# Causal attention with a linear adapter: mask products in row groups, merged first query loads, later loads and another order of the first stage

**Profile.** One profiled execution on the slowest core, in us unless ns is written; L12 is line 12 of the kernel. 1 busy time (PEld: TensorE's weight loads), 2 busy tenths in 40 slices (PEclk: granted clock), 3 DMA queues, 4 the chain that ended last, 5 costly groups with the idle time before them and its releaser, 6 DMA issues.

```text
span 1610.0 us, 37822 instructions
## 1 busy us (share of the span) xinstructions
PE 1510.7 (94%) x14546; PEld 524.7 (33%) x14546; DVE 1382.8 (86%) x1693; ACT 1244.0 (77%) x2496; POOL 125.2 (8%) x197
## 2 busy tenths in 40 slices
PE   5986999999999999999999999999999999999987
PEld 3543323533322222232222233222322223333322
DVE  6534899889999999999999989999899999998731
ACT  4531587348898989988898888898888898888674
POOL 0001101210000000000000000000000000000122
PEclk9987999999999999999999999999999999999997
DMA  4876100210000000010000000000000000100000
GB/s 130 183 160 134 48 12 20 79 58 27 7 2 7 2 7 2 7 33 2 7 2 7 7 28 7 7 7 2 19 20 7 7 3 10 33 8 7 28 5 24
DMA packets 50748, 46.76 MB, mean 29 GB/s; under 512 B 8326, under 2 KB 50184, under 8 KB 50568
## 3 DMA queue, kind: packets, MB, share of 16 engines
q1 hardware_dynamic: 49338, 43.22, 11.0%
q10 hardware_dynamic: 1234, 1.13, 0.2%
HBM read 27.28 MB, written 16.78 MB: 27 GB/s over the span
## 4 chain that ended last, share of the span: by engine, by line
PE 77%; DVE 6%; ACT 4%; issue 3%; POOL 0%; POOLq 0%; ACTq 0%; DVEq 0%
PE acc L1031 32%; PE s L976 19%; PE s L998 18%; DVE maxes L1138 5%; ACT probs L1072 4%; PE s L980 3%; PE s L1012 2%; PE s L988 2%; PE s L1014 1%; PE s L1004 1%; DVE mrows L1170 0%; DVE o_t L1176 0%; POOL probs L1109 0%; DVE negmax L1159 0%; DVE late L1145 0%
## 5 line engine op out<-in xcount | busy, mean ns | idle before, releaser
L1072 ACT ACTIVATE probs<-s 128x512 f32<-128x512 f32 (+3 forms) x2304 | 1168.5, 559 | 201.6 <-PE s L998 149.5
L1138 DVE TENSOR_REDUCE maxes<-s 128x2 f32<-128x1024 f32 (+3 forms) x1152 | 1228.1, 1126 | 71.4 <-PE s L980 43.5
L1031 PE MATMUL acc<-probs,v_sb 128*17 128x256 f32 (+2 forms) x8704 | 661.7, 383 | 1.0 <-POOL probs L1109 0.4
L998 PE MATMUL s<-q_st,k_st 50*128 50x512 f16 (+3 forms) x2304 | 430.8, 370 | 37.2 <-ACT probs L1072 34.8
L976 PE MATMUL s<-k_st,q_st 48*128 48x512 f16 (+3 forms) x2304 | 428.4, 369 | 27.2 <-DVE acc L1189 15.6
L976 PEld LDWEIGHTS s<-k_st,q_st 48*128 48x128 f16 x2304 | 116.7, 93 | 410.4 <-issue 402.7
L1031 PEld LDWEIGHTS acc<-probs,v_sb 128*17 128x17 f32 x8704 | 153.2, 96 | 254.7 <-issue 202.5
L998 PEld LDWEIGHTS s<-q_st,k_st 50*128 50x128 f16 x2304 | 111.2, 93 | 271.3 <-ACT probs L1072 232.3
L1109 POOL TENSOR_SCALAR_AFFINE_SELECT probs<-probs 128x512 f32<-128x512 f32 x128 | 81.3, 635 | 991.7 <-ACT probs L1072 991.7
L980 PE MATMUL s<-mask,ident_b 128*128 128x128 bf16 x512 | 73.6, 226 | 0.0
L832 PE MATMUL qk_ps<-late,wqkv 128*128 128x512 f32 x128 | 61.4, 632 | 9.1 <-DVE stage L787 9.1
(11 more groups left out here) (81 smaller groups left out, 345.0 us busy)
## 6 DMA issues: line engine op xcount, KB each, us to landing
qk_parts<-stage SPq DMA_DIRECT2D x32, 256.0 KB, 2.8
k_st<-qk_parts SPq DMA_DIRECT2D x48, 128.0 KB, 5.3
q_st<-qk_parts SPq DMA_DIRECT2D x192, 32.0 KB
x_sb<-in_x SPq DMA_DIRECT2D x8, 512.0 KB, 7.5
x_again<-in_x SPq DMA_DIRECT2D x32, 128.0 KB, 2.2
rest_scratch<-feed SPq DMA_DIRECT2D x32, 128.0 KB, 1.7
late<-rest_scratch SPq DMA_DIRECT2D x8, 512.0 KB, 3.9
out<-late SPq DMA_DIRECT2D x32, 128.0 KB, 1.7
```

Of the source, the lines that this page charges most:

```text
L998: mm(s2[:, (b + par) % SCORE_BANKS, q0:CH], k_at(SM, par, 2 * g + r, kc * CH + i * P, P), q_at(SM, par, n, r, q0, CH - q0), start=True, st ...
L1031: last = mm(acc[32 * j:32 * j + VW, a:b], v_sb[:, kc * NT + i, g * J + j, :], probs[:, mu % PROBS, j, a:b], start=(pos == 0 and a == q0), ...
L1072: nc.scalar.activation(probs[:, mu % PROBS, j, q0:CH], s2[:, b % SCORE_BANKS, q0:CH], ACT.Exp, scale=scale).then_inc(drained, 1)
L1138: v.tensor_reduce(out=dst, in_=s1[:, slot:slot + 2, 0:n], axis=AX.X, op=ALU.max).then_inc(s1_read, 1)
```

**Old kernel.**

- time before, median of 3: 1606.76 us (1606.22 to 1606.9)
- profiled execution: 1611.77 us, span 1610.0 us
- granted PE clock, mean: 0.978
- PE busy: 1510.7 us (94%)
- DVE busy: 1382.8 us (86%)
- ACT busy: 1244.0 us (77%)
- chain that ended last: PE 77%, DVE 6%, ACT 4%, issue 3%
- mask products (L980): 512, 73.6 us, mean 226 ns

**Reference program.**

```python
xn = _layernorm(x)
qkv = xn @ w_qkv                        # 256 -> 3 * 256, 16 heads of 16
scores = einsum('bhqd,bhkd->bhqk', q, k) / sqrt(16)
scores = where(causal, scores, -inf)
out = einsum('bhqk,bhkd->bhqd', softmax(scores), v) @ w_out
losses = (m2 @ inv_var.T - 2 * m1 @ (mu * inv_var).T + sum(mu * mu * inv_var)) / 256   # m1, m2: means over the rows
e = argmin(losses)                      # one expert of 8
y = (relu(xn @ down_W[e] + down_b[e]) @ up_W[e] + up_b[e]) @ conv_W[e].T + conv_b[e]
return x + out + (xn @ base_W.T + base_b) + y
```

**Modification.**

- The mask of a diagonal unit: instead of one product of 128 rows for each head, two products of 64 rows for each head, both in that head's own row half. The identity and the mask lie in SBUF by halves, and twice.
- The queries of chunk 2 and of chunk 7 come in 6 loads for all four groups of a chunk (`load_first_q`), instead of 24.
- Keys and queries of chunk 7 are loaded at the start of the attention's SP program, behind the first four loads of x; the first block only waits until they are stored.
- In the first block the next chunk's transposes, its copies, its layer norm and the choice of the expert come between the second and the third projection unit of a chunk, instead of ahead of the first.
- The planning model counts 200 ns for a mask instead of 150, so the order of the attention's work is made anew.

```diff
@@ -61,6 +61,15 @@
 REST_SLOTS = 2
 
 
+def queries_in(m):
+
+    return m // Q_SLOTS * Q_USE
+
+
+def maxima_in(m):
+    return queries_in(m) + DMA * 2
+
+
 def pair_chunk(p):
     return ORDER[2 * p][0]
 
@@ -105,7 +114,7 @@
     score_latency = 165
     score_column = 0.417
     row = 17
-    mask = 150
+    mask = 200
     weigh_switch = 80
     weigh_start = 130
     exp_start, exp_column, exp_least = 121, 0.85, 220
@@ -445,10 +454,12 @@
         self.on = self.late[:, 0:ON_PLACES * CH].rearrange("p (s t) -> p s t", t=CH)
         self.rest = self.late[:, ON_PLACES * CH:ON_PLACES * CH + REST_SLOTS * NT * C]\
             .rearrange("p (s t n) -> p s t n", t=NT, n=C)
-        self.ident_b = sb("ident_b", [P, P], BF16)
-        self.mask = sb("mask", [P, P], BF16)
+
+        self.ident_b = sb("ident_b", [P, 2, P], BF16)
+        self.mask = sb("mask", [P, 2, P], BF16)
         self.cexp = sb("cexp", [P, 1])
         self.k_in = [ctx.enter_context(nc.semaphore(f"k_in{c}")) for c in range(NCH)]
+        self.first_in = [ctx.enter_context(nc.semaphore(f"first_in{s}")) for s in range(Q_SLOTS // NG)]
         self.q_in = [ctx.enter_context(nc.semaphore(f"q_in{s}")) for s in range(Q_SLOTS)]
         self.sel_in = ctx.enter_context(nc.semaphore("sel_in"))
         self.const_in = ctx.enter_context(nc.semaphore("const_in"))
@@ -479,6 +490,17 @@
             row = par * HALF + r * D
             sp.dma_start(kept.q_st[row:row + D, slot, :, :],
                          src.rearrange("(h two d) t -> two d h t", two=2, d=D)[par]).then_inc(kept.q_in[slot], DMA)
+
+
+def load_first_q(sp, kept, parts_d, i):
+
+    qc = ORDER[i * NG][0]
+    for par in range(2):
+        for r, part in enumerate(Q_PARTS):
+            src = parts_d[part * C:(part + 1) * C, qc * CH:(qc + 1) * CH]
+            row = par * HALF + r * D
+            sp.dma_start(kept.q_st[row:row + D, i * NG:(i + 1) * NG, :, :].rearrange("p s r t -> p (s r) t"),
+                         src.rearrange("(h two d) t -> two d h t", two=2, d=D)[par]).then_inc(kept.first_in[i], DMA)
 
 
 def layernorm_projections(nc, io, scratch, kept):
@@ -601,14 +623,9 @@
                              io["conv_W"][bass.ds(expert * P, P), :]).then_inc(expert_in, DMA)
                 sp.dma_start(brow[R:R + 1, :], io["conv_b"][bass.ds(expert, 1), :]).then_inc(expert_in, DMA)
 
-            def load_parts(c):
-
+            def parts_written(c):
                 for u in range(4):
                     sp.wait_ge(parts_out[u], DMA * (c + 1))
-                load_k(sp, kept, parts_d, c)
-                for n in range(Q_SLOTS):
-                    if ORDER[n][0] == c:
-                        load_q(sp, kept, parts_d, n)
 
             for c in range(3):
                 load_x(c)
@@ -617,7 +634,7 @@
                 if c + 3 < NCH:
                     load_x(c + 3)
                 for u in range(4):
-                    if c == NCH - 1 and u == 0:
+                    if c == NCH - 1 and u == 2:
                         load_expert()
                     sp.wait_ge(lo_ready, c * 4 + u + 1)
                     sp.dma_start(
@@ -625,13 +642,18 @@
                         .rearrange("(s n) t -> n s t", s=2)[(u % 2) * P:(u % 2 + 1) * P],
                         stage[:, u, :, :]).then_inc(parts_out[u], DMA)
                 if c == 1:
-                    sp.dma_start(kept.ident_b[:, :], io["identity_b"]).then_inc(kept.const_in, DMA)
-                    sp.dma_start(kept.mask[:, :], io["mask"]).then_inc(kept.const_in, DMA)
+                    sp.dma_start(kept.ident_b[:, :, :].rearrange("p i n -> p (i n)"), io["identity_b"]).then_inc(kept.const_in, DMA)
+                    sp.dma_start(kept.mask[:, :, :].rearrange("p i n -> p (i n)"), io["mask"]).then_inc(kept.const_in, DMA)
                     sp.dma_start(kept.w_out[:, :, :], io["w_out"].rearrange("(g p) n -> p g n", p=P))\
                       .then_inc(kept.const_in, DMA)
                 if c:
-                    load_parts(c - 1)
-            load_parts(NCH - 1)
+                    parts_written(c - 1)
+                    load_k(sp, kept, parts_d, c - 1)
+                    for i in range(Q_SLOTS // NG):
+                        if ORDER[i * NG][0] == c - 1:
+                            load_first_q(sp, kept, parts_d, i)
+
+            parts_written(NCH - 1)
 
         @block.scalar
         def _(act):
@@ -665,14 +687,15 @@
             root(0)
             act.wait_ge(total_ready, 1)
             nc.scalar.activation(norm[:, :], total[:, :], ACT.Sqrt).then_inc(norm_ready, 1)
+            take_transposed(0)
             root(1)
-            take_transposed(0)
             for c in range(NCH):
-                if c + 2 < NCH:
-                    root(c + 2)
-                if c + 1 < NCH:
-                    take_transposed(c + 1)
                 for u in range(4):
+                    if u == 2:
+                        if c + 1 < NCH:
+                            take_transposed(c + 1)
+                        if c + 2 < NCH:
+                            root(c + 2)
                     act.wait_ge(qk_ready, c * 4 + u + 1)
                     wait(act, parts_out[u], c * DMA)
                     nc.scalar.activation(stage[:, u, 0, :], qk_ps[:, u % 2, :], ACT.Copy).then_inc(hi_ready, 1)
@@ -769,20 +792,21 @@
             link(v.tensor_tensor(mmiv[:, :, :], miv[:, :, :], muT[:, :, :], ALU.mult))
 
             for c in range(NCH):
-                if c + 2 < NCH:
-                    layernorm(c + 2)
                 if c == NCH - 1:
                     dve.wait_ge(tp_squared, 2 * NCH)
                     link(v.tensor_reduce(out=m1s[:, :], in_=sum1[:, :, :], axis=AX.X, op=ALU.add))
                     link(v.tensor_reduce(out=m2s[:, :], in_=sum2[:, :, :], axis=AX.X, op=ALU.add))
                     link(v.tensor_scalar(m1[:, :], m1s[:, :], 1.0 / T, None, ALU.mult))
                     v.tensor_scalar(m2[:, :], m2s[:, :], 1.0 / T, None, ALU.mult).then_inc(mean_ready, 1)
-                    dve.wait_ge(loss_ready, 1)
-                    link(v.tensor_scalar(nloss[:, :], tp[0:1, 0, 0:E], -1.0 / C, None, ALU.mult))
-                    link(v.max(best[:, :], nloss[:, :]))
-                    v.max_index(index[:, :], best[:, :], nloss[:, :]).then_inc(index_ready, 1)
                 for u in range(4):
                     n = c * 4 + u
+                    if u == 2 and c + 2 < NCH:
+                        layernorm(c + 2)
+                    if u == 2 and c == NCH - 1:
+                        dve.wait_ge(loss_ready, 1)
+                        link(v.tensor_scalar(nloss[:, :], tp[0:1, 0, 0:E], -1.0 / C, None, ALU.mult))
+                        link(v.max(best[:, :], nloss[:, :]))
+                        v.max_index(index[:, :], best[:, :], nloss[:, :]).then_inc(index_ready, 1)
                     dve.wait_ge(hi_ready, n + 1)
                     v.tensor_tensor(stage[:, u, 1, :], qk_ps[:, u % 2, :], stage[:, u, 0, :],
                                     ALU.subtract).then_inc(lo_ready, 1)
@@ -821,12 +845,13 @@
             transpose(0)
             pe.wait_ge(w_scaled, 1)
             for c in range(NCH):
-                if c + 1 < NCH:
-                    transpose(c + 1)
-                else:
-                    choose()
                 pe.wait_ge(tp_copied, c * 2 + 2)
                 for u in range(4):
+                    if u == 2:
+                        if c + 1 < NCH:
+                            transpose(c + 1)
+                        else:
+                            choose()
                     wait(pe, lo_ready, c * 4 + u - 1)
                     for h in range(2):
                         last = mm(qk_ps[:, u % 2, :], wqkv[:, h, u * P:(u + 1) * P],
@@ -937,6 +962,10 @@
 
             for f in range(FEEDS):
                 load_x_again(f)
+            load_k(sp, kept, parts_d, NCH - 1)
+            for i in range(Q_SLOTS // NG):
+                if ORDER[i * NG][0] == NCH - 1:
+                    load_first_q(sp, kept, parts_d, i)
             for k, u in enumerate(UNITS):
                 for _, c, t in PLAN.feeds_at.get(k, ()):
                     f = c * FT + t
@@ -969,15 +998,21 @@
                 slot = 2 * (k % 2)
                 n = P * (t + 1) if kc is None else CH
                 at = (qc if kc is None else kc) * CH
-                pe.wait_ge(q_in[m % Q_SLOTS], m // Q_SLOTS * Q_USE + Q_LOAD)
+                if m < Q_SLOTS:
+                    pe.wait_ge(kept.first_in[m // NG], Q_LOAD)
+                else:
+                    pe.wait_ge(q_in[m % Q_SLOTS], queries_in(m))
                 pe.wait_ge(k_in[at // CH], DMA * 6)
                 wait(pe, s1_read, k - UNIT_SLOTS + 1)
                 for par in range(2):
                     last = mm(s1[:, slot + par, 0:n], q_at(SK, par, m, r, t * P, P),
                               k_at(SK, par, 2 * g + r, at, n), start=True, stop=kc is not None)
                 if kc is None:
-                    for par in range(2):
```

(19 more changed lines are left out.)

**Effect.** New time over old: 0.9749, so faster.

The changed kernel takes 1567.43 us, the median of 4 runs (1563.05 to 1573.27), against 1606.83 us of the kernel before beside it: 39.4 us less, a ratio of 0.9749 with a 95% interval of 0.9714 to 0.9785.

What follows compares the result with a forecast made beforehand. It took PE's waits in the first stage and at the border, and mask products on PE with DVE nearly solid, as limits: 9 + 12.5 + 1 + 4 = 26.5 us off 1606.8, so 1580 us, range 1569 to 1592.

Steps and rivals of the forecast that it cites:

- a shorter wait in the first stage: Chunk 2's query loads fill SP's queue ahead of staging stores; six loads remove most of PE's 8.02 us wait and slow restart: 9 us.
- the border of the blocks: Between PE's last first-block product and the attention: without the last 24 query loads PE starts near 129, 12.5 us earlier.
- the clock: At the attention's start: a shorter PE idle should also spare about 1 us of slow clock.
- the masks: In the attention's diagonal units: cheaper mask products save at most 18 us on PE, of which perhaps 4 us reach the end.
- the cost of a mask: Per diagonal unit on PE: 0.27 us for two full products, about 0.2 us for two concurrent pairs without change of row grouping.
- The share that reaches the end: Of at most 18 us saved on PE, perhaps 4 us, as DVE is 86% busy and nearly solid in the middle.
- The units between transposes: In the first stage: they keep the same work and PE is nearly solid there, so they were given nothing.
- The other side: Four mask products don't overlap, 0.44 us instead of 0.27: 44 us more on PE against 22.5 gained, 1628 us; slower 0.03.

**Why the direction was right and the size was not.**

**The outcome.** Two things made the kernel 39.4 us faster (1606.8 to 1567.4 us). The attention starts 24 us earlier; with the mask products and the order of the attention's work as before, that alone gave 1579.6 us, 27.3 us less. (Merged loads, later loads and the new order of the first stage all act on that start; only the last was put back alone, the parts of the others are read from timelines.) The masks in row groups gave the rest: on top of the earlier start they took the kernel from 1579.6 to 1563.7 us, and putting full-row masks back into the changed kernel cost 21 us (1588.4). The remade order of the attention's work gave nothing: without it the changed kernel took 1563.7 us, 3.8 us less by medians, with overlapping intervals. With full-row masks the kernel with the remade order took 8.8 us more than the one without (1588.4 and 1579.6 us), which points the same way.

**The forecast was 26.5 us:** 9 for a shorter wait in the first stage, 12.5 at the border of the blocks, 1 for the clock, 4 for the masks. Its direction and its account of the border held. It fell 13 us short, and 12 of these are the mask: 16 us where 4 were forecast.

**The step that failed: the cost of a mask.** The forecast gave two full-row products 0.27 us and four half-row ones about 0.2 us, at most 0.07 x 256 = 18 us on PE. Measured from start to start, a diagonal unit (the score products of two heads for 128 queries, with their mask) of 512 keys went from 0.54 to 0.34 us where other score products follow it, 0.20 us less. Over all 256 units, compared one by one between two kernels that differ in the masks alone, the saving on PE is about 43 us (an estimate from the medians of the units without idle time). The bare scores let the next product in after 0.23 us, so the old mask cost 0.31 us and the new one 0.11. The forecast had nearly the old cost and put the new one at double. With one of the two full products taken away the unit still took 0.48 us: the second product is worth 0.06 us, the first 0.25. The old cost was mostly not the products' length but PE's change from products in row halves to one over all rows and back, and the new ones need no such change. What follows a unit decides this: with score products in row halves behind it (256 keys or more) it gained 0.20 us, with a product over all 128 rows and 128 columns behind it, for which PE has to leave the row halves anyway, it gained 0.01 us (15 units), though its masks had changed in the same way. The Trainium skill's page "TensorEngine Tiling (Array Packing)", section "Key Properties", has this rule: "Mode switching requires drain". The traces agree that the change costs time: in the unit of 512 keys 0.09 us less ahead of the mask and 0.11 us less behind it once the mask stays in the row halves of its scores.

**The share that reaches the end was also low.** The forecast let 4 of 18 us through, 22%. Measured, 16 of about 43 us came through, 37%, or 21 us in the kernels with the remade order. Part of the rest became waiting right behind the units: with PE's idle time counted in, they shrank by 24 us and not by 43, and PE's waits for DVE's maxima rose from 8.2 to 15.3 us. It doesn't come evenly. Between kernels with the old order of work, with and without the new masks, an item (four heads of a chunk) has 8 diagonal units, worth about 1.3 us of PE. In the chunks 6, 5 and 4 the gap grows by 0.2 to 0.8 us for nearly every item, and by 0.4 to 1.3 us for nearly every one in the chunks 3 and 1, where an item is short and its diagonal units are a large part of it; in the last chunk it falls from 14.3 back to 10.0 us, which is not explained. In the long chunks DVE leaves little room: between 400 and 800 us of the kernel before PE is busy 98% and DVE 97%. And where DVE ends last, a shorter mask is worth nothing: at 227 us of the kernel after the chain that ended last goes from a mask straight into 3.5 us of maxima.

**The earlier start: 21.5 us forecast (9 + 12.5, without the clock), 23.9 us measured, by another sum.**
- The border, between PE's last product of the first block and the attention's first, was right: the block ended without waiting for 24 query loads of 11.15 us, and PE's idling fell from 15.64 to 2.60 us. PE was 11.4 us ahead at the last projections of the first stage and 23.9 us ahead at the first product of the attention: 12.5 us, as forecast.
- The wait for staging tiles was overrated. With the queue held 2.80 us instead of 12.04 us by the queries, PE still waited 3.51 us instead of 8.02, and still restarted slowly (5.22 us at a granted clock of 0.70 for what takes 3.60 at 1.00; 5.83 us at 0.60 before). Wait and restart gave 5.1 us, and a wait of 1.04 us at the fourth chunk went too; over this stretch PE's lead grew from 4.7 to 11.4 us, 6.7 us instead of 9 (6.7 to 7.6 in the five profiled kernels with this first stage). The forecast counted the queue alone. With the queue free, PE waited, through DVE and ACT, for a store that landed 11.4 us after its issue (4.7 us before), behind six key loads and the six query loads, which landed about 1 us apart. The Trainium skill's page "DMA: Bandwidth & Descriptors", section "Rules for kernel authors", says to coalesce small transfers, with those under 64 KB mostly overhead. The trace agrees for the queue: 24 loads of 32 KB held it 12.04 us, 6 of four times the size 2.80 us, so about 0.5 us for each load of either size. It does not for the landing of what stands behind them, as the bytes stay the same.
- The units between transposes were given nothing, on the ground that PE is nearly solid in that stage. It is not solid at its first chunk: it waited 5.18 us for the second chunk's layer norm ahead of a projection whose inputs were ready. The new order fills that wait, and PE is 4.6 us ahead after the first chunks. With the old order put back the attention started 5.7 us later and the kernel took 1577.3 us. Of these 9.8 us only the 5.7 are explained by the start; the rest is not settled, though that kernel's profiled run had a clock of 0.75 and 0.74 from 160 to 180 us, where the change's had 1.00.

**The clock.** The forecast allowed 1 us. In the profiled runs the lead of the kernel with the early start alone grew from 24.4 to 27.3 us by the time the first four heads were done, though the work and its order are those of before. Before, the granted clock was at half, 0.50 (1.2 of 2.4 GHz), while PE idled from 130 to 140 us, and 0.72 in the window from 140 to 150 us, in which the attention starts; in every kernel with the earlier start the window from 140 to 150 us has 1.00. So that dip goes with the long idling. The next one, 0.66 from 180 to 190 us before and 1.00 with the early start alone, does not: four of the other kernels with an earlier start have one of 0.51 to 0.85 between 160 and 180 us. No cause was found for it or for the later ones (0.83 at 580 us, 0.79 at 1000 us). The profiled run of the kernel before had a lower clock than most of its runs (0.978, and 0.978 to 0.986), and between medians the kernel with the early start alone gained 27.3 us in all, so about 3 us beyond the start are left for the clock and anything else.

**The other side** was given in the forecast as 1628 us, if the four mask products did not overlap and cost 0.11 us each. They cost 0.11 us together, and 0.11 us again when their order was changed so that the halves meet only once (1570.7 us, not told apart from the change).

**What to carry to other kernels.**

- Cost a small product that sits between others by starts, from the product ahead of it to the one behind it, against the same stretch without it. Its duration and its group's busy time (73.6 us before, 71.7 after, for a step that gave 16 us) hide the change of row groups. A mask or bias product should use the rows of the products that it accumulates onto, at least where products in the same rows follow: ahead of a product over all rows it gained 0.01 us here.
- "Busy 100% in this stage" doesn't cover its first round: look for the first product whose inputs were ready while the engine waited for the next chunk's preparation. And a block should not end on loads that the next stage needs only later.

**What the runs showed of the hardware.**

- Dips of the granted clock go with the spread. From 120 us on the eight profiled runs each have 6 to 14 windows of 10 us with a mean clock below 0.97. Some are at places of their own; seven of the eight runs have one between 310 and 350 us (0.66 to 0.94), and all have them in their last 60 us. Two of those before, at 180 and 340 us, come right behind windows with PE busy 95 and 96%. The four runs of the change took 1563.05 us at a mean clock of 0.994, 1565.38 at 0.991, 1569.48 at 0.988 and 1573.27 at 0.987. So a difference of 4 us between two of these kernels is not told by medians of four runs, and a kernel with less work (one mask product) came out 6 us slower at a lower clock.
- The change's lead over the kernel before falls from 28.3 to 24.2 us between the ends of the first and the second four heads of chunk 7, with 0.83 in its window from 410 to 420 us, where the kernel before has 1.00. All four kernels with the remade order lose 4.1 to 5.3 us there and have a dip between 400 and 480 us; of the three with the old order only one does (2.4 us). But three of the four have it back within 1 us by the end of chunk 7, so the remade order may simply finish these heads later. Whether it brings the dip about was not tested.
- Doubling the instructions cost nothing that shows: four products of 64 rows in two row halves hold PE for 0.11 us together, 0.06 us for each pair, and one full product behind another full one cost the same 0.06 us.
